# Gating the second half of the tokens inside the expert loop, with the 40-column one-hots on GpSimd

**Trace summary.** One profiled execution on the slowest core, in us unless ns is written; L12 is line 12 of the kernel. 1 busy time (PEld: TensorE's weight loads), 2 busy tenths in 40 slices (PEclk: granted clock), 3 DMA queues, 4 the chain that ended last, 5 costly groups with the idle time before them and its releaser, 6 DMA issues.

```text
span 2030.0 us, 27428 instructions
## 1 busy us (share of the span) xinstructions
PE 1814.3 (89%) x8914; PEld 1505.3 (74%) x8914; DVE 1389.2 (68%) x2529; ACT 976.3 (48%) x1623; POOL 1018.0 (50%) x1124
## 2 busy tenths in 40 slices
PE   6879999999899999989999998999999577999980
PEld 6567777878788777877878787877787576888860
DVE  2556666887787687778768777877776666423548
ACT  1136565555556465646655565555555441333320
POOL 0024543575567457556745764574556421224645
PEclk9889998999899899989989999999999555999995
DMA  6536432324222332322332233123224642456988
GB/s 186 186 122 200 150 113 72 109 64 160 73 84 94 109 97 81 134 90 85 102 110 84 89 114 115 63 94 119 84 73 141 198 153 67 153 166 206 326 286 311
DMA packets 130025, 267.20 MB, mean 132 GB/s; under 512 B 15448, under 2 KB 40664, under 8 KB 129752
## 3 DMA queue, kind: packets, MB, share of 16 engines
q1 hardware_dynamic: 107648, 205.02, 30.1%
q0 software_dynamic: 22240, 60.44, 9.9%
HBM read 198.63 MB, written 66.79 MB: 131 GB/s over the span
## 4 chain that ended last, share of the span: by engine, by line
PE 56%; DVE 22%; issue 7%; ACT 6%; POOL 5%; DMA 2%; PEldq 0%; SPq 0%; DVEq 0%; POOLq 0%; ACTq 0%
PE ps L925 14%; PE ps L927 13%; PE ps L926 13%; PE ps L1064 4%; DVE arena L1475 3%; DVE small L1469 3%; ACT arena L726 3%; PE ps L1098 2%; DVE turning L1445 2%; DVE work L1503 2%; ACT arena L770 2%; PE ps L1318 2%; PE ps L1281 2%; DVE h1r L1565 1%; DVE arena L1456 1%
## 5 line engine op out<-in xcount | busy, mean ns | idle before, releaser
L925 PE MATMUL ps<-arena 128*128 128x512 f32 (+1 forms) x1280 | 502.8, 393 | 53.7 <-DVE arena L1456 17.5
L926 PE MATMUL ps<-arena 128*128 128x512 f32 (+1 forms) x1280 | 481.3, 376 | 0.0
L927 PE MATMUL ps<-arena 128*128 128x512 f32 (+1 forms) x1280 | 480.7, 376 | 0.0
L562 POOL TENSOR_TENSOR arena<-small,arena 128x512 fp32r<-128x512 f32 x192 | 261.7, 1363 | 334.0 <-ACT small L772 334.0
L770 ACT ACTIVATE arena<-small 128x512 fp32r<-128x512 f32 x320 | 201.9, 631 | 441.9 <-DVE small L1469 439.8
L925 PEld LDWEIGHTS ps<-arena 128*128 128x128 f32 x1280 | 247.0, 193 | 123.7 <-issue 47.0
L1469 DVE SCALAR_TENSOR_TENSOR small<-ps,con 128x512 f32<-128x512 f32 x320 | 218.8, 684 | 88.2 <-PE ps L1064 88.0
L927 PEld LDWEIGHTS ps<-arena 128*128 128x128 f32 x1280 | 246.3, 192 | 43.9
L926 PEld LDWEIGHTS ps<-arena 128*128 128x128 f32 x1280 | 247.6, 193 | 39.7 <-issue 3.6
L726 ACT ACTIVATE arena<-ps 128x512 fp32r<-128x512 f32 x292 | 171.5, 590 | 182.5 <-PE ps L927 103.8
L1064 PE MATMUL ps<-arena 128*128 128x512 f32 (+1 forms) x768 | 213.9, 361 | 0.0
(11 more groups left out here) (238 smaller groups left out, 3506.1 us busy)
## 6 DMA issues: line engine op xcount, KB each, us to landing
arena<-head_o SPq DMA_DIRECT2D x56, 1024.0 KB, 4.9
hw<-head_w SPq DMA_DIRECT2D x64, 512.0 KB, 3.6
pair_d<-small SPq DMA_DIRECT2D x78, 256.0 KB, 2.5
work<-in_x SPq DMA_DIRECT2D x8, 1024.0 KB, 6.2
head_o<-arena SPq DMA_DIRECT2D x8, 1024.0 KB, 4.3
table_d<-zeros SPq DMA_DIRECT2D x4, 2048.0 KB, 11.7
work<-in_x POOLq DMA_DIRECT2D x8, 1024.0 KB, 6.8
x_d<-work SPq DMA_DIRECT2D x8, 1024.0 KB, 6.9
```

The source lines that it names most:

```text
L562: pool.tensor_tensor(prob[:, g, 1, :], expo[:, g, :], prob[:, g, 0, :].bitcast(F32), ALU.subtract).then_inc(s["e_lo_pool"], 1)
L925: pe.matmul(o, wgt(0), act_(0), start=first, stop=False, skip_group_check=held)
L926: pe.matmul(o, wgt(1), act_(0), start=False, stop=False, skip_group_check=held)
L927: return pe.matmul(o, wgt(0), act_(1), start=False, stop=last, skip_group_check=held)
```

**Starting point.**

| | us |
|---|---|
| median of 3 runs | 2028.98 (2025.32 to 2033.61) |
| profiled execution | 2031.82, span 2030.0 |
| TensorE busy | 1814.3 (89% of the span) |
| VectorE busy | 1389.2 (68%) |
| ScalarE busy | 976.3 (48%) |
| GpSimd busy | 1018.0 (50%) |
| chain that ended last | PE 56%, DVE 22%, issue 7%, ACT 6%, POOL 5%, DMA 2% |

**Task.**

```python
def ffn(x, gate_w, W, atoms, expert_atom_weights, importance, mask_idx):
    xt = x.reshape(-1, 512)                               # 4096 tokens
    logits = jnp.clip(xt @ gate_w.T, -50.0, 50.0)         # 8 experts
    top_w, top_idx = jax.lax.top_k(logits, 2)
    rw = jax.nn.softmax(top_w, axis=-1)
    deltas = jax.nn.softmax(expert_atom_weights, axis=-1) @ atoms
    weighted = deltas * jax.nn.sigmoid(importance)        # 8 x 4096 sparse entries
    vals = jnp.einsum('tk,tks->ts', rw, weighted[top_idx])
    contrib = jax.ops.segment_sum((xt[:, mask_idx % 512] * vals).T, mask_idx // 512, num_segments=512)
    return xt @ W.T + contrib.T

x = x + ga * attention(layernorm(x) * (1 + ca) + sa)
x = x + gb * ffn(layernorm(x) * (1 + cb) + sb, ...)
```

**Modification.** Only the first half's 16 tiles are gated in the front; their list is made from them alone. The second half's tiles are loaded, transposed (turn_b) and gated inside the expert loop, one after each of the first 16 blocks; the second half's selection, ranks and places follow between blocks 5 and 20, its one-hots and index matmuls at blocks 22 to 29 (before: blocks 0 to 7). The last batch's normalisation and modulation, before in the front on VectorE and GpSimd, move to VectorE in blocks 0 to 3. GpSimd adds W to all four pieces of a table tile (before: two, VectorE the other two). VectorE takes the last tile's four pieces around the list's steps. For the first half's list GpSimd makes the 40-column one-hot operand, VectorE only the 128-column one. h_d becomes two tensors, one for each half; the scratch of the routing moves to other buffers.

```diff
-        h_d = nc.dram_tensor("h_d", [B * S, D], F32, kind="Internal").ap()
+        h_d = [nc.dram_tensor(f"h_d{a}", [TH * P, D], F32, kind="Internal").ap() for a in range(HALVES)]
...
+            row = 4
             for k in range(1, KT):
                 for n in range(4):
+                    for t in range(row, min(TH, row + 1 + n % 2)):
+                        load_row(t)
+                    row += 1 + n % 2
                     need(sp, "ew_lo", (k - 1) * 4 + (n + 5))
                     table_piece(k, n)
-                    for t in range(2):
-                        load_row(4 + 2 * ((k - 1) * 4 + n) + t)
-            sp.wait_ge(s["h_out"], 16 * B)
-            for t in range((B - 1) * NT, TILES):
-                load_row(t)
+            def load_row_b(i):
+                if i == TH - NT:
+                    sp.wait_ge(s["h_out"], 16 * B)
+                if i >= 2:
+                    need(sp, "turn_b", i - 1)
+                sp.dma_start(brow[:, i % 2, :], h_tile[TH + i]).then_inc(row_slot[i % 2], 16)
...
+            pool.dma_start(lastrow[:, 0, :], gates_d[B - 1, 2 * D:3 * D].partition_broadcast(P)).then_inc(s["modrow_in"], 16)
+            pool.dma_start(lastrow[:, 1, :], gates_d[B - 1, 3 * D:4 * D].partition_broadcast(P)).then_inc(s["modrow_in"], 16)
             def dense(k):
-                for n in (0, 2):
+                for n in range(4):
                     pool.wait_ge(tab_slot[n], k * 16 + 16)
                     pool.tensor_tensor(tab[n], tab[n], dense_piece(k, n), ALU.add).then_inc(s["ew_f_pool"], 1)
...
-            modulate(B - 1, range(NT // 2))
-            need(pool, "hm", (B - 1) * 2 * NT + NT)
-            need(pool, "hm_dve", NT // 2)
-            pool.dma_start(h_t[B - 1], xres).then_inc(s["h_out"], 16)
             dense(3)
             def pick(j):
                 if j >= 4:
-                    need(pool, "turned", TILES + j - 3)
-                pool.indirect_dma_start(picked[j % 4], None, h_d, bass.IndirectOffsetOnAxis(ap=rows_of[:, j:j + 1], axis=0)).then_inc(pick_slot[j % 4], 16)
+                    need(pool, "turned", TH + j - 3)
+                pool.indirect_dma_start(picked[j % 4], None, h_d[j // NB], bass.IndirectOffsetOnAxis(ap=rows_of[:, j:j + 1], axis=0)).then_inc(pick_slot[j % 4], 16)
...
+            need(pool, "placed", 1)
+            for n in range(2 * TH):
+                u, choice, t = n % 4, n // TH, n % TH
+                if n >= 4:
+                    need(pool, "idx_mm", n - 3)
+                pool.tensor_scalar(hot[:, 1, u, 0:IW], fold[:, 0:IW], place_blk[:, choice, t:t + 1], token1[:, t:t + 1],
+                                   ALU.is_equal, ALU.mult).then_inc(s["hot_b"], 1)
             need(pool, "idx", 1)
             for j in range(NB):
                 pick(j)
+                if j == 2 * NT - 1:
+                    need(pool, "hm_dve", NT)
+                    pool.dma_start(h_t[B - 1], xres).then_inc(s["h_out"], 16)
...
-                need(act, "ew_f" if n % 2 else "ew_f_pool", k * 2 + (n // 2 + 1))
+                need(act, "ew_f_pool", k * 4 + (n + 1))
                 act.activation(ew[:, 0, k, :, n * QD:(n + 1) * QD], tab[n].rearrange("p n e -> p e n"),
                                ACT.Copy).then_inc(s["ew_hi"], 1)
@@ -893,15 +924,20 @@
             for k in range(KT):
                 for n in range(4):
+                    piece = k * 4 + n
                     high_weights(k, n)
-                    for t in range(2):
-                        turned((k * 4 + n) * 2 + t)
-            need(act, "g_d", 1)
-            act.activation(thin[:, TILES:2 * TILES], thin[:, 0:TILES], ACT.Exp).then_inc(s["g_e"], 1)
+                    for t in range(min(TH, (3 * piece + 1) // 2), min(TH, (3 * piece + 4) // 2)):
+                        turned(t)
+            def turned_b(i):
+                need(act, "turn_b", i + 1)
+                need(act, "lg_mm", TH + i - 3)
+                act.activation(hT[:, i % 4, :, :], TURNB.rearrange("p (k n) -> p k n", k=KT), ACT.Copy).then_inc(s["hT_ev"], 1)
...
+                if j < TH:
+                    turned_b(j)
+                if j == TH + 4:
+                    need(act, "g_d", 1)
+                    act.activation(thin[:, TILES:2 * TILES], thin[:, 0:TILES], ACT.Exp).then_inc(s["g_e"], 1)
...
+            def turn_b(i):
+                pe.wait_ge(row_slot[i % 2], 16 * (TH // 4 + i // 2) + 16)
+                if i:
+                    need(pe, "hT_ev", TH + i)
+                for k in range(KT):
+                    mm = pe.transpose(TURNB[:, k * P:(k + 1) * P], brow[:, i % 2, k * P:(k + 1) * P], ident)
+                mm.then_inc(s["turn_b"], 1)
+            def ranks(a):
+                need(pe, "hots", a + 1)
+                flat = chosen16.rearrange("p t e -> p (t e)")
+                pe.matmul(RANK[a], later16, flat, start=True, stop=False)
+                for n in range(1, TH):
+                    mm = pe.matmul(RANK[a][:, n * E:TH * E], ones16, flat[:, 0:(TH - n) * E], start=False, stop=(n == TH - 1))
+                mm.then_inc(s["ranked"], 1)
+                need(pe, "totals", a + 1)
+                pe.matmul(TOTAL[a], ones, sums, start=True, stop=True).then_inc(s["ranked"], 1)
             done(pe, "rl", 2 * back + 1)
             for t in range(3):
                 turn(t)
-            for t in range(TILES):
-                if t + 3 < TILES:
+            for t in range(TH):
+                if t + 3 < TH:
                     turn(t + 3)
                 logits(t)
-
...
+            ranks(0)
...
             def index(a, n):
                 need(pe, "hot_ab", a * 2 * TH + (n + 1))
+                if a == 0:
+                    need(pe, "hot_b", n + 1)
                 u = n % 4
                 pe.matmul(IDX[a], hot[:, 0, u, :], hot[:, 1, u, 0:IW], start=(n == 0), stop=(n == 2 * TH - 1)).then_inc(s["idx_mm"], 1)
...
             for j in range(NBLK):
                 if j + 1 < NBLK:
                     turn_rows(j + 1)
+                if j == NB:
+                    need(pe, "exp_of", 2)
                 expert(j)
-                if j < TH // 2:
+                if j < TH:
+                    turn_b(j)
+                if 1 <= j <= TH:
+                    logits(TH + j - 1)
+                if j == TH + 2:
+                    ranks(1)
+                if TH + 6 <= j < TH + 6 + TH // 2:
                     for n in range(4):
-                        index(1, j * 4 + n)
+                        index(1, (j - TH - 6) * 4 + n)
...
-                add_dense(k, 1)
-                low_weights(k, 0)
-                low_weights(k, 1)
-                add_dense(k, 3)
-                low_weights(k, 2)
-                low_weights(k, 3)
+                for n in range(4):
+                    low_weights(k, n)
...
+            def choose(a):
+                need(dve, "top", 2 * TH * (a + 1))
+                link(V.tensor_copy(topf, topi[:, half_of[a], 0:2]))
+                V.tensor_tensor(first_hot, iota_t, topf[:, :, 0:1].broadcast_to(wide), ALU.is_equal)
+                link(V.tensor_tensor(second_hot, iota_t, topf[:, :, 1:2].broadcast_to(wide), ALU.is_equal))
+                V.tensor_tensor(chosen16, first_hot, second_hot, ALU.add).then_inc(s["hots"], 1)
+                need(dve, "hots", a + 1)
+                V.tensor_reduce(sums, chosen16.rearrange("p t e -> p e t"), AX.X, ALU.add).then_inc(s["totals"], 1)
+            def starts(a):
+                need(dve, "ranked", 2 * a + 2)
...
+            def places(a):
+                V.tensor_tensor(product[:, 0:TH, :], spot, first_hot, ALU.mult)
+                link(V.tensor_tensor(product[:, TH:2 * TH, :], spot, second_hot, ALU.mult))
+                link(V.tensor_reduce(place_f, product, AX.X, ALU.add))
...
+                V.tensor_copy(place_blk[:, :, half_of[a]], cut_i[:, :, 0:TH]).then_inc(s["placed"], 1)
+                link(V.tensor_copy(place_low[:, :, half_of[a]], cut_i[:, :, TH:2 * TH]))
+            def rows_and_experts(a):
+                need(dve, "idx_mm", (a + 1) * 2 * TH)
+                V.tensor_scalar(rows_of[:, a * NB:(a + 1) * NB], IDX[a][:, 0:NB], -1.0, 0.0, ALU.add, ALU.max).then_inc(s["idx"], 1)
...
+            def modulate_last(t):
...
+                link(V.tensor_tensor(xres[:, t, :], xres[:, t, :], lastrow[:, 0, :], ALU.mult))
+                V.tensor_tensor(xres[:, t, :], xres[:, t, :], lastrow[:, 1, :], ALU.add).then_inc(s["hm_dve"], 1)
...
             def hots(a, n):
                 u, choice, t = n % 4, n // TH, a * TH + n % TH
                 if a * 2 * TH + n >= 4:
                     need(dve, "idx_mm", a * 2 * TH + n - 3)
-                V.tensor_scalar(hot[:, 0, u, :], countf, place_low[:, choice, t:t + 1], None, ALU.is_equal)
+                ins = V.tensor_scalar(hot[:, 0, u, :], countf, place_low[:, choice, t:t + 1], None, ALU.is_equal)
+                if a == 0:
+                    ins.then_inc(s["hot_ab"], 1)
+                    return
```

(191 more changed lines are left out.)

28 lines of the change are left out of this document (11 added, 17 removed).

**Outcome.** Faster: a run takes 1.2% less time than it did.

| | before | after |
|---|---|---|
| median of 4 runs, us | 2028.74 (2025.32 to 2033.61) | 2003.97 (2003.11 to 2005.4) |
| profiled execution, span, us | 2030.0 | 2002.3 |
| ratio, 95% interval | | 0.9877 (0.9856 to 0.9898) |

The account below looks back on a forecast made before the run. The prediction took TensorE to set the pace, at half clock between attention and experts and without a gap in the expert loop. 54 + 3 - 20 - 6 = 31 us saved, 2029 to about 1998 us, range 1980 to 2017.

Parts of the forecast that it names:

- the saving forecast between attention and the experts: Between attention and the expert blocks: 54 us from sixteen tiles leaving, plus 3 us from GpSimd's one-hots.
- stalls booked for the loop: Expert loop: VectorE's selection, ranking and last batch's modulation, in order with the operand splits, add an estimated 6 us.
- 54 us for sixteen tiles fewer in the front: Front, attention to last selection: 94.5 us for 28 tiles, 3.4 us each; sixteen fewer save about 54 us.
- TensorE at half clock sets the pace: Between attention and the expert blocks: TensorE is the limit at clock 0.50, about 2.46 us of each tile its own work.
- The rate of 3.4 us "with the waits": Front: time per gated tile including waits for reloaded table pieces and rows, from 94.5 us for 28 tiles.
- The prediction's way to a slower time: Table pieces hold the front: it shortens by 10 us only, loop grows 20 us and stalls 25: 2064 us; chance 0.06.
- At most 3 us gained by GpSimd's one-hots: First half's list: VectorE's 32 one-hots of 308 ns (9.9 us) go to GpSimd; index products and handshakes limit the gain.
- Zero for everything else between the last selection and the first expert product: Those 30 us: half-sized ranking shortens a little, two table pieces put between lengthen a little; counted as zero.
- 1.23 us for each tile in the loop: Expert loop: sixteen tiles return at full clock for half of 2.46 us each, costing 20 us.
- 6 us of stalls in the loop: Expert loop: estimated cost of VectorE's selection, ranking and last batch's modulation standing in order with the operand splits.

**Why the prediction was right, and where its steps missed.**

**The cause.** The prediction was 1998 us, 1980 to 2017, faster; 2003.97 us was measured. The gain comes from one thing: the second half's gating left the stretch between attention and the experts. Before, 49.8 us of that stretch lay between the selection of the first half's last tiles and that of the second half's; after, nothing lies there. The expert loop pays 22.4 us of it back, and the way from the last selection to the first expert product grew by 6.6 us. With 3.1 us gained ahead of the selections and 0.8 lost in the tail, the profiles differ by 23.1 us from the end of attention on; the medians by 24.8. That the total came within 6 us is luck in part: the saving forecast between attention and the experts was 10.7 us too high, and stalls booked for the loop that mostly did not come gave 4.2 of them back.

**54 us for sixteen tiles fewer in the front: the size held, the reason only in part.** The prediction read 3.4 us for each of 28 tiles and counted sixteen of them. Up to the last selection the front lost 52.9 us (49.8 and 3.1). The prediction also said that TensorE at half clock sets the pace. In the kernel before, two waits of TensorE took 11.9 of the 49.8 us (6.7 for a row load, 5.2 for ScalarE's copy of a tile), its tiles most of the rest, and with the last batch's normalisation and modulation out its tiles ran 34.9 us without a gap. But it was not the only limit. Taking 18 us of gate products from the second half's tiles, in the kernel before, gave only 6.7 us; taking the last batch's normalisation and modulation out gave 7.0; both together 12.4. Of the 49.8 us, 37.5 were left with both gone. The chain reads there as a ring of row loads, table reloads, ScalarE's rounding and VectorE's remainders; no run took that ring apart. The change gained the whole 49.8 us since it moved all of the second half's gating, with the modulation, and the last table tile. The rate of 3.4 us "with the waits" took these waits to shrink with the tiles. That this came out right was luck in part, as all sixteen table pieces are still completed: the last four now stand behind the last selection, where the way grew.

**GpSimd's additions to the table: not what held the front.** The prediction's way to a slower time had the table pieces holding the front, with GpSimd adding all sixteen. Done alone in the kernel before, that made the kernel 4.2 us faster (ratio 0.9983, 0.9973 to 0.9992). It gained 2.6 us ahead of the first half's last selection, which answers to the 3.1 us gained there by the change.

**At most 3 us gained by GpSimd's one-hots: the wrong sign.** The prediction counted VectorE's 308 ns as saved and then expected index products and handshakes to set the pace. GpSimd's 40-column one-hot took 512 ns (median), it was busy for 17.08 us without a gap, and the index products followed 0.48 us apart. With VectorE making both, they followed 0.41 us apart, and the way from its first one-hot to the first gather took 14.05 us instead of 16.2. This part of the change thus cost 2.1 us. GpSimd's first one took 2.27 us, beside VectorE's table piece of 1.99 us.

**Zero for everything else between the last selection and the first expert product: some 4.7 us too low.** With VectorE making both one-hots that way was still 34.1 us, with 29.4 before. By the traces 3.5 of these 4.7 us lie ahead of VectorE's first one-hot and 1.2 behind the first gather. In the changed kernel's trace two pieces of the table (3.34 and 1.99 us) stand ahead of the one-hots, and a 128-column comparison of VectorE took 2.00 us beside an addition of GpSimd, the next one 0.28. That half-sized ranking would balance them was a guess. What each of them costs was not tried, and the size is rough: in the changed kernel with gate products out of the loop, the whole way took 38.0 us instead of 36.0 with the same code there, and three such 128-column steps took 1.94 to 2.05 us, where the changed kernel has one.

**1.23 us for each tile in the loop: right.** Blocks with a tile took 4.48 us and those without 3.19, so 1.29 us for each of sixteen, 20.6 us. Leaving three of four gate products out in the loop took 10.6 us off the time, where they were 9.5 us of TensorE's work. In the front, the same products were 18 us of TensorE's work and brought 6.7. The granted clock is 1.00 in the loop and 0.50 in the front, and a tile's four gate products take 0.79 us at the one and 1.51 at the other. The Trainium skill, TensorE: Matmul & The Clock Gate, section "What's actually happening", says that the clock has two states, 1.2 and 2.4 GHz; the trace agrees.

**6 us of stalls in the loop: too high.** Beside the tiles' 20.6 us the loop grew by 1.8 us, with TensorE busy in all 50 of the 50 us from 1700 on. VectorE's selections and its other work there fitted behind the operand splits: it was busy for 12.96 us in the same window.

**What to carry to other kernels.**

Work that stands ahead of a loop only because its results are needed in the loop's second half can go into the first half, even where the loop has no gap: here it paid its own time there, and took its whole chain of waits out of the front. Price the front by its stretch between two milestones, not by the busiest engine in it: taking a part's busy time off one engine tells how much of the stretch comes back before the next limit holds, here 7.1 us for 18. A small elementwise operation handed to an idle engine helps only if that engine's pace with it is below the pace of the pair on one engine; here it was 0.48 us against 0.41.

**What the runs showed of the hardware.**

GpSimd's 128x4 operations of the Newton step, the inverse square root of the layer norm (L615, L616), took 1.76 to 1.87 us while VectorE worked on table pieces (L1817) without a pause, and 0.20 us right behind. In the kernel before, VectorE ran no table piece beside all but the last of these steps, and they took 0.19 to 0.23 us. From the timelines of GpSimd and of VectorE after the change:

```profile
1600.05 1.87 POOL L615 TENSOR_TENSOR nrx<-nrx 128x4 f32<-128x4 f32 x1
1602.10 1.76 POOL L616 TENSOR_TENSOR nrx<-nrx 128x4 f32<-128x4 f32 x1 [0.18 <-POOL nrx L615]
...
1608.22 0.20 POOL L616 TENSOR_TENSOR nrx<-nrx 128x4 f32<-128x4 f32 x1 [0.18 <-POOL nrx L615]
```
```profile
1599.35 8.30 DVE L1817 TENSOR_TENSOR arena<-work,arena 128x1024 fp32r<-128x1024 f32 x4
```

The Trainium skill, GPSIMD Engine Reference, section "1. Specifications", says that GpSimd shares its SBUF interfaces with VectorE and contends with its instructions that have two SBUF inputs; these rows agree, as L1817 subtracts one SBUF tensor from another. The other way round, VectorE's three 128-column steps behind the last selection (two comparisons and their sum, two inputs each) took 0.28 and 0.29 us between GpSimd's additions to the table and 1.94 to 2.05 us beside them.

The same page, section "4.1 Engine selection", calls one-input work on GpSimd roughly line-rate. At 40 columns, with two per-partition scalars, it was 512 ns on GpSimd, beside VectorE's other one-hots, against 294 on VectorE; for an operation this short the measurement decides.
